# Wider GpSimd products in a scan, and expert sums accumulated in the output itself

## The edit

GpSimd multiplies two neighbouring tiles in one instruction of 1024 columns; the C row is read twice through a broadcast dimension. Scanned tiles and products each get six buffers, held as three contiguous pairs. TensorE adds y four tiles behind the turning, and most slots of the side work move by one or two tiles. To make room the turned inputs (dtuT) have one buffer for all groups, and the router's turned input is copied, multiplied and read in halves. The expert sums accumulate in the output tensor; the zeroed spare rows and the copy at the end are gone. Empty places of an expert's last tile get a row number worked out on VectorE (with eight small matrix products), a row of the output that no other place of that tile has; their gate is zero. SyncE reports the first two experts without waiting for the first gathered rows, and loads the other W2 after the second gathers.

```diff
-    HSL = 4
-    GSL = 5
+    HSL = 6
+    GSL = 6
     WSL = 2
     DSL = 3
     DECAY_LEAD = 4
     W_LEAD = 8
-    Y_LAG = 3
+    Y_LAG = 4
     LOADS = 12
     STEP_TILES = NS * ND
     U = NG * STEP_TILES
-    EVAC_AT = [1, 2, 3, 4]
-    YT_AT = [4, 6, 8, 10]
-    GATE_AT = [6, 8, 10, 12]
-    MIX_FROM = [14, 28]
-    STATS_AT = [24, 39]
-    ROOT_AT = [24, 39]
-    NORM_AT = [26, 41]
-    H2_AT = [27, 42]
-    SKIP_AT = [24, 25, 26, 27, 38, 39, 40, 41]
-    X2T_AT = [43, 45]
-    X2C_AT = [44, 46]
-    LOGIT_AT, LOGC_AT = [47, 48], 49
-    DTU_AT = [41, 43, 48, 50]
-    DTT_AT = [51, 53, 55, 57]
-    DTC_AT = [52, 54, 56, 58]
+    EVAC_AT = [2, 3, 4, 5]
+    YT_AT = [5, 7, 9, 11]
+    GATE_AT = [7, 9, 11, 13]
+    MIX_FROM = [15, 29]
+    STATS_AT = [26, 40]
+    ROOT_AT = [26, 40]
+    NORM_AT = [28, 42]
+    H2_AT = [28, 43]
+    SKIP_AT = [25, 26, 27, 28, 39, 40, 41, 42]
+    X2T_AT = [44, 48]
+    X2C_AT = [45, 49]
+    LOGIT_AT = [46, 50]
+    LOGC_AT = [47, 51]
+    DTU_AT = [42, 44, 46, 48]
+    DTT_AT = [52, 54, 56, 57]
+    DTC_AT = [53, 55, 57, 58]
...
-    sum_dram = nc.dram_tensor("sums", [NTOK + P, C], F32).ap()
+    sum_dram = out.rearrange("s t c -> (s t) c")
...
+        rows_sb = sb("rows_sb", [P, 4, C])
+        xt, yt = rows_sb[:, 0:2, :], rows_sb[:, 2:4, :]
...
-        dtuT = carve(2, GT, DI)
+        dtuT = carve(GT, DI)
         wT = carve(WSL, GT, DI)
         decay_all = carve(ASL, GW)
         turn_sb = carve(ND, GW)
-        h_arena = carve(GW)
+        h_arena = carve(4, GW)
         g_arena = carve(2, GW)
+        x2T = carve(BANK)
 
         decay = [decay_all[:, k, :] for k in range(ASL)]
-        h_buf = [hT[:, 0:GW], hT[:, GW:2 * GW], h_arena, h_own[:, :]]
-        g_buf = [xt[:, :, :].rearrange("p k c -> p (k c)"), yt[:, :, :].rearrange("p k c -> p (k c)"),
-                 g_arena[:, 0, :], g_arena[:, 1, :], g_own[:, :]]
+        h_pair = [hT[:, :].rearrange("p (k w) -> p k w", w=GW), h_arena[:, 0:2, :], h_arena[:, 2:4, :]]
+        g_pair = [rows_sb[:, :, :].rearrange("p k c -> p (k c)").rearrange("p (k w) -> p k w", w=GW), g_own[:, :, :],
+                  g_arena]
+        h_buf = [h_pair[k // 2][:, k % 2, :] for k in range(HSL)]
+        g_buf = [g_pair[k // 2][:, k % 2, :] for k in range(GSL)]
         dtu = yg = turn_sb
         y_turned = turn_sb.rearrange("p d (j t) -> p d j t", t=L)
         x2 = hact[:, :].rearrange("p (j c) -> p j c", c=C)
-        x2T = turn_sb.rearrange("p d w -> p (d w)")[:, GT * C:2 * GT * C]
...
-            sp.wait_ge(s["setup_done"], 1)
-            sp.dma_start(sum_dram[NTOK:NTOK + P, :], zero_row[:, :]).then_inc(s["zero_stored"], 16)
...
             sp.wait_ge(s["lists_ready"], 1)
-            for k in range(2):
-                sp.wait_ge(x_in[k], 16)
             for e in range(E):
+                if e == W2_EARLY:
+                    sp.wait_ge(s["spares_ready"], 1)
+                    for k in range(2):
+                        sp.wait_ge(x_in[k], 32)
                 if e >= W2_EARLY:
                     load_w2(e)
                 sp.wait_ge(e_in[e], 32)
                 sp.sem_inc(s["experts_ready"], 1)
 
             sp.wait_ge(s["yt_added"], 16 * TILES)
-            sp.dma_start(out.rearrange("s t c -> (s t) c"), sum_dram[0:NTOK, :]).then_inc(s["out_stored"], 16)
-            sp.wait_ge(s["out_stored"], 16)
...
-            def product(u):
+            def products(u):
                 q, d = u // ND, u % ND
                 if d == 0:
                     pool.wait_ge(c_in[q % CSL], 16 * (q // CSL) + 16)
-                pool.wait_ge(s["scan_ready"], u + 1)
+                pool.wait_ge(s["scan_ready"], u + 2)
                 if u >= GSL:
-                    pool.wait_ge(s["g_used"], u - GSL + 1)
-                nc.gpsimd.tensor_tensor(g_buf[u % GSL], h_buf[u % HSL], c_bc[:, q % CSL, :],
-                                        ALU.mult).then_inc(s["g_ready"], 1)
+                    pool.wait_ge(s["g_used"], u - GSL + 2)
+                nc.gpsimd.tensor_tensor(g_pair[u // 2 % 3], h_pair[u // 2 % 3], bc(c_bc[:, q % CSL, :], 1, 2, GW),
+                                        ALU.mult).then_inc(s["g_ready"], 2)
...
-                if d == ND // 2 and g > 1:
-                    pool.wait_ge(s["logits_ready"], g - 1)
...
-                    product(g * STEP_TILES + v)
                     if g > 0 and v in ROOT_AT:
                         root(g - 1, ROOT_AT.index(v))
+                    if v % 2 == 0:
+                        products(g * STEP_TILES + v)
...
                 act.wait_ge(s["dtu_turned"], g * GT + j + 1)
-                nc.scalar.activation(dtuT[:, g % 2, j, :], source, ACT.Copy).then_inc(s["dtuT_ready"], 1)
+                if g > 0:
+                    act.wait_ge(s["wT_ready"], GT * (NS * g - 1) + j + 1)
+                nc.scalar.activation(dtuT[:, j, :], source, ACT.Copy).then_inc(s["dtuT_ready"], 1)
...
-                nc.scalar.activation(x2T[:, bass.ts(half, BANK)], o_ps[:, :], ACT.Copy).then_inc(s["x2T_ready"], 1)
-
-            def logits_copy(g):
-                act.wait_ge(s["logits_ready"], g + 1)
-                past()
-                nc.scalar.activation(lg[:, bass.ts(g, GT), :], o_ps[:, :].rearrange("p (i e) -> p i e", e=P)[:, :, 0:E],
+                nc.scalar.activation(x2T, o_ps[:, :], ACT.Copy).then_inc(s["x2T_ready"], 1)
+
+            def logits_copy(g, half):
+                act.wait_ge(s["logits_ready"], 2 * g + half + 1)
+                i = g * GT + 2 * half
+                nc.scalar.activation(lg[:, i:i + 2, :], o_ps[:, 0:2 * P].rearrange("p (i e) -> p i e", e=P)[:, :, 0:E],
...
-            chain.then(nc.vector.scalar_tensor_tensor(out=to_t[:, :], in0=unused, scalar=spare[:, 0:1],
-                                                      in1=from_t[:, :], op0=ALU.mult, op1=ALU.add))
...
+            chain.then(nc.vector.tensor_scalar(in_last, in_last, float(P), None, ALU.add))
+            chain.then(nc.vector.tensor_scalar(cum_e, cum_e, -1.0, None, ALU.add))
+            chain.then(nc.vector.scalar_tensor_tensor(out=spare_t, in0=unused, scalar=float(2 * NTOK),
+                                                      in1=from_t[:, :], op0=ALU.mult, op1=ALU.add))
+            chain.settle()
+            chain.then(nc.vector.tensor_tensor(last_tile, bc(iota_t[:, :], 1, E, TILES), bc(cum_e, 2, E, TILES),
+                                               ALU.is_equal))
+            chain.settle()
+            chain.then(nc.vector.tensor_tensor(last_of, last_tile, bc(spare_t, 1, E, TILES), ALU.mult))
+            chain.settle()
+            chain.then(nc.vector.reduce_sum(first_free, last_of, AX_X))
+            chain.settle()
+            chain.then(nc.vector.tensor_scalar(first_free, first_free, token[:, 0:1], None, ALU.subtract))
+            chain.settle()
+            chain.then(nc.vector.tensor_tensor(first_free, first_free, in_last, ALU.add))
+            chain.settle()
+            for e in range(E):
+                nc.vector.tensor_scalar(hot_b[:, e, :], iota_p[:, :], first_free[:, e:e + 1], None,
+                                        ALU.is_ge).then_inc(s["taken_ready"], 1)
+            chain.then(nc.vector.tensor_tensor(of_tile, bc(tile_f, 2, TILES, E), bc(iota_p[:, 0:E], 1, TILES, E),
+                                               ALU.is_equal))
+            dve.wait_ge(s["taken_counted"], 1)
+            chain.then(nc.vector.tensor_tensor(after, taken_ps[:, 0:E], in_last, ALU.subtract))
+            chain.settle()
+            chain.then(nc.vector.tensor_tensor(of_tile, of_tile, bc(after, 1, TILES, E), ALU.mult))
+            chain.settle()
+            chain.then(nc.vector.reduce_sum(spare_t, of_tile, AX_X))
+            chain.settle()
+            chain.then(nc.vector.tensor_scalar(spare_t, spare_t, token[:, 0:1], None, ALU.add))
+            chain.settle()
+            chain.then(nc.vector.tensor_tensor(spare_t, spare_t, unused, ALU.mult))
+            chain.settle()
+            chain.then(nc.vector.tensor_tensor(to_t[:, :], spare_t, from_t[:, :], ALU.add))
+            chain.settle()
+            dve.sem_inc(s["spares_ready"], 1)
...
+                pe.wait_ge(s["taken_ready"], e + 1)
+                ins = mm(taken_ps[:, e:e + 1], hot_b[:, e, :], ones[:, 0:1])
+            ins.then_inc(s["taken_counted"], 1)
```

More of the change, by code:

```diff
@@ L111, in tower_kernel @@
         token = sb("token", [P, SEQS])
-        spare = sb("spare", [P, 1])
         power = sb("power", [P, SEQS])
@@ L142, in tower_kernel @@
         hT = sb("hT", [P, KH * P])
-        yt = sb("yt", [P, 2, C])
         c_bc = sb("c_bc", [P, CSL, GW])
-        g_own = sb("g_own", [P, GW])
+        g_own = sb("g_own", [P, 2, GW])
         skip_diag = sb("skip_diag", [P, ND, P])
-        h_own = sb("h_own", [P, GW])
         warm = sb("warm", [P, 1])
-        zero_row = sb("zero_row", [P, C])
         psum = [ctx.enter_context(nc.psum_tensor(f"bank{b}", [P, BANK], F32)) for b in range(8)]
@@ L256, in tower_kernel @@
```

(58 more changed lines are left out.)

3 lines of the change are left out of this document (removed).

## The computation

```python
deltaA = jnp.exp(dt[..., None] * A)
deltaBu = dt[..., None] * Bm[:, :, None, :] * xconv[..., None]
_, h = jax.lax.associative_scan(combine, (deltaA, deltaBu), axis=1)   # h = deltaA * h + deltaBu
y = jnp.einsum('bldn,bln->bld', h, Cm) + xconv * Dskip
y = y * silu(z)
out = jnp.einsum('bld,od->blo', y, W_out) + residual
...
router_probs = softmax(x_flat @ router_w.T); top 2 per token, renormalized to cw
for e in range(8):
    output = output + cw[:, e:e + 1] * (new_gelu(x_flat @ w1[e].T + b1[e]) @ w2[e].T + b2[e])
h = h + output
```

## Where the time went without the edit

| What | us |
|---|---|
| median of 3 runs (lowest, highest) | 902.91 (900.52, 904.08) |
| the profiled execution's own time | 900.15 |
| its span | 898.3 |
| busy PE / DVE / ACT / POOL | 732.9 / 555.7 / 561.8 / 520.4 |
| ScalarE's move of one expert's W1 (line 765), mean | 1.91 |
| GpSimd's product (line 500), median | 1.28 |

### One profiled run, no edit

How to read it: one execution, slowest core, us unless ns; L and a number is a source line. 1 busy time by engine, 2 the same in 40 slices (tenths; PEclk the granted TensorE clock), 3 DMA queues, 4 the chain that set the end, 5 groups by cost and what they waited for, 6 DMA issues and landing times.

```text
span 898.3 us, 15318 instructions
## 1 busy us (share of the span) xinstructions
PE 732.9 (82%) x4818; PEld 623.5 (69%) x4819; DVE 555.7 (62%) x924; ACT 561.8 (63%) x847; POOL 520.4 (58%) x434
## 2 busy tenths in 40 slices
PE   0787977058978998899889997359999999999993
PEld 0333332047867897789778986359999999999992
DVE  2838784369979897989798995923333333333331
ACT  0257756579989998999899991034444444444430
POOL 4414265549999999999999993012333333333331
PEclk9997988579999999999999999679999999999997
DMA  6010000011111112431253150747222222222224
GB/s 131 22 27 1 2 2 1 0 47 49 60 38 57 48 49 84 147 100 49 82 148 100 58 166 1 188 118 211 35 37 39 39 37 35 35 35 35 35 29 112
DMA packets 45869, 55.87 MB, mean 62 GB/s; under 512 B 15408, under 2 KB 33328, under 8 KB 45664
## 3 DMA queue, kind: packets, MB, share of 16 engines
q1 hardware_dynamic: 37568, 42.97, 15.7%
q0 software_dynamic: 8256, 12.33, 8.3%
HBM read 45.71 MB, written 11.67 MB: 64 GB/s over the span
## 4 chain that ended last, share of the span: by engine, by line
PE 56%; ACT 18%; DVE 10%; POOL 6%; issue 5%; DMA 1%; SPq 1%; POOLq 0%; DVEq 0%; ACTq 0%
PE bank L1182 41%; ACT arena L679 7%; PE bank L1266 7%; ACT arena L685 7%; PE bank L1278 5%; DVE hT L944 2%; DVE arena L875 2%; POOL arena L465 1%; PE bank L1440 1%; DVE h_own L944 1%; POOL rstdg L452 1%; SPq L325 1%; DMA router_sb<-in_router 1%; DVE hact L865 1%; PE bank L1257 1%
## 5 line engine op out<-in xcount | busy, mean ns | idle before, releaser
L679 ACT ACTIVATE arena<-arena 128x512 f32<-128x512 f32 x256 | 181.4, 711 | 22.6 <-PE bank L1266 20.5
L685 ACT ACTIVATE arena<-arena 128x508 f32<-128x508 f32 x256 | 180.2, 706 | 11.1 <-DVE arena L925 11.1
L1266 PE MATMUL bank<-ident,arena 128*128 128x128 f32 x1024 | 159.9, 280 | 26.0 <-ACT arena L679 12.9
L549 POOL DMA_INDIRECT sums<-yt,to_u x39 | 61.9, 1587 | 174.5 <-DVE from_u L1134 86.2
L944 DVE TENSOR_TENSOR_SCAN hT<-arena,bank 128x512 f32<-128x512 f32 x128 | 152.5, 1207 | 16.4 <-PE bank L1266 8.3
L1266 PEld LDWEIGHTS bank<-ident,arena 128*128 128x128 f32 x1024 | 120.5, 144 | 50.8 <-ACT arena L679 25.4
L1182 PEld LDWEIGHTS bank<-xT,arena 128*128 128x128 f32 x1248 | 148.2, 195 | 7.2 <-ACT arena L765 3.4
L1182 PE MATMUL bank<-xT,arena 128*128 128x128 f32 x1248 | 148.7, 278 | 4.7 <-ACT xT L760 4.7
L1141 DVE TENSOR_TENSOR bank<-bank,b1T 128x512 f32<-128x512 f32 x78 | 54.6, 700 | 83.7 <-PE bank L1182 83.7
L765 ACT ACTIVATE arena<-arena 128x2048 f32 x39 | 74.5, 1910 | 37.4 <-SPq L409 29.8
L1153 DVE TENSOR_TENSOR yt<-bank,h_res 128x256 f32<-128x256 f32 x39 | 16.6, 425 | 107.4 <-PE bank L1182 107.4
(11 more groups left out here) (195 smaller groups left out, 1279.0 us busy)
## 6 DMA issues: line engine op xcount, KB each, us to landing
c_bc<-c_rows SPq DMA_DIRECT2D x64, 256.0 KB, 3.2
arena<-in_w SPq DMA_DIRECT2D x16, 1024.0 KB, 6.7
expert_in<-hact SPq DMA_DIRECT2D x4, 512.0 KB, 4.4
sums<-h_res SPq DMA_DIRECT2D x4, 512.0 KB, 5.2
arena<-in_w_in SPq DMA_DIRECT2D x1, 1024.0 KB, 5.3
h_res<-in_b SPq DMA_DIRECT2D x1, 1024.0 KB, 9.2
xt<-expert_in,from_u POOLq DMA_INDIRECT x39, 2.8
sums<-yt,to_u POOLq DMA_INDIRECT x39, 3.8
```

Source lines behind the costliest of these rows:

```text
L549: nc.gpsimd.indirect_dma_start(out=sum_dram, out_offset=bass.IndirectOffsetOnAxis(ap=to_u[k][:, :], axis=0), in_=yt[:, k, :], in_offset=No ...
L679: nc.scalar.activation(wT[:, q % WSL, j, :], dtuT[:, g % 2, j, :], ACT.Copy, scale=bT[:, j, q:q + 1]).then_inc(s["wT_ready"], 1)
L685: nc.scalar.activation(seqs(decay[u % ASL])[:, :, 1:L], seqs(dt_sb[:, g, d, :])[:, :, 1:L], ACT.Exp, scale=a_sb[:, d, n:n + 1]).then_inc(s ...
L1266: ins = nc.tensor.transpose(dbt_ps[u % DSL][:, bass.ts(j, P)], wT[:, q % WSL, j, bass.ts(d, P)], ident[:, :])
```

## Forecast, written ahead of the run

GpSimd and ScalarE were taken as nearly equally full in the scan stage, with ScalarE's 1.22 us per tile binding after the change; 902.9 - 8.9 - 1.6 - 9 = 883 us, 873 to 892 in 8 of 10 cases.

## On the chip

The kernel now needs 1.8% less time.

The changed kernel took 886.68 us (median of 4 runs, 885.7 to 887.02) against 902.81 us of the kernel before (median of 4 runs, 900.52 to 904.08): a ratio of 0.9822, with a 95% interval of 0.9801 to 0.9844. The profiled execution took 886.4 us and has a span of 884.5 us, where the one before took 900.15 us and has 898.3 us. So 13.8 us of the difference can be followed in the two traces; the rest is that the profiled execution of before lies 2.7 us under its median.

The account below looks back on a forecast made before the run.

Parts of the forecast that it names:

- The scan term: Scan stage, about 194 to 545 us: 9 us of ScalarE's 18.4 us of waiting for TensorE would come back.
- its first half: Scan stage, GpSimd: fixed part paid once per two tiles, 0.1 to 0.2 us saved per pair, 13 to 25 us over 128 pairs.
- The other half: Scan stage: ScalarE's two passes, 1.22 us per tile, then bind, so little of the steady state is gained.
- the 331 us: Scan stage, ScalarE: 256 x 1.22 = 312 us, about 331 with its 38 or so copies near 0.5 us.
- The term of the final copy: Kernel end: from the copy's issue at 889.40 us to the span's end at 898.3, 8.9 us go away entirely.
- The term of the experts' start: Experts' start: ScalarE's first weight move no longer held for gathered rows, row copy follows the turn at once; about 1.6 us.
- VectorE's part: Experts' start: added index arithmetic on VectorE, some 6 us, fits before its first bias add near 601.7 us.

## Looking back

### Why the prediction was right on the whole and wrong in its parts

The forecast was 883 us, from 902.9 less 8.9 for the final copy, 1.6 at the start of the experts and 9 in the scan stage. Measured were 886.7 us, a gain of 16.1 us where 19.5 were forecast. That the sum came so near is in part luck: in the traces the scan stage gave 4.6 us more than its term and the copy 5.2 us less, and these two errors nearly cancel. Two stretches that had no term went the other way, 3.3 us between the last scan and the first gather and 2.1 us ahead of the first scan.

**The main cause.** Most of the gain, 13.6 us between the first scan and the last, rests on moved slots, above all those of the next group's input products on GpSimd (dt by the convolved input, called dtu) and of their turns on TensorE. With products of one tile and everything else of the change, putting back the slots of the dtu products, their turns and copies, and of the mix, the statistics and the norm, made the scan stage 349.8 us instead of 334.5: nothing is left of the gain over the 348.1 us of before. Putting back only the three lists for the dtu products made it 346.3 us, and TensorE waited 11.1 us for these products in three waits.

Before, the last of the four products stood in slot 50 and the first turn that needs all four in slot 51. GpSimd, at 1.24 us per product, ran behind by then, and TensorE stood 3.63 us at the first group's end, with the transposes that feed the scans behind it in its program. Now the last product is in slot 48 and the first turn in slot 52, and that wait is 0.57 us. By the code, the earlier products need the turned router input to have a buffer of its own: it lay where the third and fourth dtu products go, and they had to wait for the logits in slot 48. The single buffer for dtuT is what makes the room.

By place, 6.1 of the 13.6 us came out of the last quarters of the first three groups, where the dtu turns stand, 3.5 out of their third quarters, where the dtu products begin, and 3.3 out of the second quarters of the last three groups, where the mix, the statistics and the norm stand (22.06 us before, 20.95 after). So the 11.8 us that the old dtu slots cost in the changed kernel aren't their share of the gain. Old buffers alone cost 4.1 us, and the old lag 7.1, of which 6.9 lie in the first quarters of the last three groups, where ScalarE's and VectorE's evacuation of y stands; the parts overlap. The kernel before with moved slots alone was not run.

The Trainium skill, PSUM — Partial Sum Buffer, section "Engine vs sequencer instructions", says that matmuls start and complete in program order. This trace agrees: after a group of matmuls that began at 257.82 us TensorE stood for 3.63 us until 262.05, although ScalarE was waiting for transposes further down in the program, for 3.87 us until 263.19.

**The scan term, 9 us, was too small, and its first half fell.** The prediction began with GpSimd's fixed cost, paid once per two tiles. That saving is real, 0.13 us per pair from start to start (2.35 us instead of twice 1.24), but was worth nothing here: with products of one tile again, all else changed, the stage is 334.5 us as with wide ones, and the kernel takes 884.7 us (0.9816 of before, 0.9787 to 0.9845) against 886.7 (0.9822, 0.9801 to 0.9844). A product of 1024 columns takes 2.38 us and one of 512 takes 1.30, that is 2.11 ns per further column; an estimate from these two leaves 0.22 us that doesn't grow with the columns, and at 2048 columns gives about 4,540 ns. The Trainium skill, GPSIMD Engine Reference, section 3.1 "Elementwise — side-by-side cycle accounting", has 4,497 ns for a two-input add of N = 2048 in float32. The estimate from this trace lies within 1% of that figure.

The other half, that ScalarE's two passes of 1.22 us per tile set the pace of the steady state, held only in part. With half of one pass left out the whole stage shrank by 5.6 us, with half of GpSimd's products left out by 1.6. In the second quarter of the first group ScalarE sets the pace: it takes 19.57 us, or 1.22 per tile, 17.78 with half of that pass left out, and 19.56 with half of the products left out. In the second quarter of the second group, with the first group's output projection and norm beside the scans, it is 20.95 us in the changed kernel and with either half left out, and TensorE is busy for 20.72 of it; that TensorE sets the pace there is likely, but its work was not lightened alone. So the 331 us that the prediction added up from ScalarE's work alone lie near the measured 334.5 in part by luck.

What the change could win was the waiting, and the prediction said so, but counted half of ScalarE's 18.4 us (between 260 and 520 us); the changed kernel kept only 4.4. The prediction named later slots and buffers together and did not look up which wait ended last at the end of a group; the table of waits had it, 8.6 us of TensorE behind the dtu products in three waits.

**The term of the final copy, 8.9 us, was the one that was oversized.** It measured 3.7 us. The step took the time from the copy's issue to the end of the span as time that goes away. But GpSimd's closing drain, 8.88 us, started at 885.4 us, and ran under the copy until 894.3. Without the copy the drain ends last: 875.4 + 8.9 = 884.3 us, and the span ends at 884.5. With the separate sums and the copy put back, and nothing else, the drain ends 3.7 us before the copy, and from the last accumulating store to the end it is again 12.6 us instead of 8.9.

**The term of the experts' start, 1.6 us, came out in size and not in its way.** ScalarE's weight move did go ahead of the rows' landing, and the row copy follows the turn at once (0.03 us instead of 2.5). But the prediction looked only at VectorE for the new index arithmetic. Its eight counting products stand on TensorE ahead of the turn of the first gathered rows and held it until 585.3 us (6.2 us from the first gather index to the turn, before 3.9); from the first gather index to the copy of those rows it is 6.9 us, before 7.1. (VectorE's part did fit, though the bias add at 601.7 us that the prediction measured it by is the second; the first began at 598.7.) What was gained came behind it: the first up projection took 5.27 us instead of 6.72. In the kernel before, TensorE had done only one turn of 0.66 us between 586.3 us and this projection, and the granted clock was 0.50 of full speed (the lower of the two levels, 1.2 GHz) between 595 and 600 us. In the changed kernel it had done the counting products just ahead, and the granted clock was 0.55 between 585 and 590 us and 1.00 (2.4 GHz) from 590 to 595. That the counting products brought the rise forward is argued from these rows and was not tried alone.

**What the prediction left out.** The way from the last scan to the third norm is 1.5 us longer, since the last product is that of a pair (2.38 us) and no longer of one tile: it is 16.7 us instead of 15.2, and 15.6 with products of one tile again. The last 16 logit products took 3.46 us of the chain instead of 1.86, at a granted clock of 0.52 of full speed (close to the lower level, 1.2 GHz) between 548.6 and 552.1 us, against 1.00 (2.4 GHz) between 558.6 and 560.6 before. With the final copy put back they took 3.46 again, with products of one tile 2.61 and with half of GpSimd's products left out 1.86, all with the same logit products; what decides it stays open.

### What to carry to other kernels

When engines share a nearly full stage, look for the wait that an in-order engine has in front of the critical work, and move the supplier's slot away from the consumer's; here four slots between them instead of one were worth more than a cheaper instruction on an engine that seemed to set the pace. Before taking the end of a kernel as saved, look at what every engine still does under it: the second-longest closing chain is what remains. To learn what one part of a combined change is needed for, undo that part alone in the changed kernel; what that costs is not the part's share of the gain, as here the undone parts cost 26.5 us together and the gain was 13.6.

### What the hardware showed that was not expected

GpSimd's closing drain (DRAIN, the last instruction of its block but for semaphores) took 8.88 us in each kernel whose closing instructions are shown here, where its last instructions are indirect DMAs; the drains of the other engines took 7 ns to 2.8 us. What it does in that time the traces don't show.
